# Block-diagonal queries for the attention scores, word-half reads of the split parts, and plain float32 for 256-column products

**Trace summary.** One profiled execution on the slowest core, in us unless ns is written; L12 is line 12 of the kernel. 1 busy time (PEld: TensorE's weight loads), 2 busy tenths in 40 slices (PEclk: granted clock), 3 DMA queues, 4 the chain that ended last, 5 costly groups with the idle time before them and its releaser, 6 DMA issues.

```text
span 59.1 us, 1281 instructions; the slowest of 8 cores (56.2 to 59.1 us)
## 1 busy us (share of the span) xinstructions
PE 49.0 (83%) x439; PEld 33.8 (57%) x439; DVE 42.3 (72%) x150; ACT 29.8 (50%) x62; POOL 34.6 (59%) x53
## 2 busy tenths in 40 slices
PE   4960999998999996999999999994596899999000
PEld 1300787875678563555645653993392777899000
DVE  0600108699999999999949895884999978983430
ACT  0810005669699968767495872589150044522000
POOL 4700785048988999999998079089980084000310
PEclk9999999999999999999999999999999999999995
DMA  0798689899989961000000000000000000000002
GB/s 0 99 201 240 163 204 279 299 316 320 338 294 322 366 266 33 17 0 0 11 0 0 0 0 11 0 6 0 0 0 0 0 6 0 0 0 0 0 0 89
DMA packets 3030, 5.73 MB, mean 97 GB/s; under 512 B 720, under 2 KB 2256, under 8 KB 2640
## 3 DMA queue, kind: packets, MB, share of 16 engines
q1 hardware_dynamic: 2736, 5.39, 30.7%
q10 hardware_dynamic: 288, 0.26, 1.4%
HBM read 5.52 MB, written 0.13 MB: 96 GB/s over the span
## 4 chain that ended last, share of the span: by engine, by line
PE 60%; DVE 16%; DMA 8%; POOL 4%; ACT 3%; issue 3%; POOLq 1%; SPq 1%; DVEq 0%
DMA x_tr<-xT 8%; PE t_bank L651 7%; PE t_bank L527 7%; PE t_bank L645 6%; PE s_bank L697 5%; PE t_bank L750 5%; PE s_bank L667 5%; DVE wd_parts L1043 4%; PE s_bank L750 4%; PE t_bank L536 4%; POOL rms L344 4%; PE s_bank L609 3%; PE s_bank L612 3%; DVE o_tok L1008 2%; PE s_bank L675 2%
## 5 line engine op out<-in xcount | busy, mean ns | idle before, releaser
L932 DVE CUSTOM_DVE_ANT_0 masked<-s_bank,mask_pick 128x128 bf16<-128x128 f32 (+1 forms) x32 | 9.4, 347 | 0.0
L443 ACT ACTIVATE prob<-t_bank 128x384 f32<-128x384 f32 x16 | 7.7, 491 | 3.2 <-PE t_bank L651 2.9
L344 POOL TENSOR_TENSOR rms<-ss,half_power 128x4 f32<-128x4 f32 x4 | 4.3, 1077 | 3.4 <-DVE ss L1003 3.3
L340 POOL TENSOR_TENSOR wu_parts<-wu_sb,wu_parts 128x512 fp32r<-128x512 f32 x4 | 5.4, 1350 | 0.2
L651 PE MATMUL t_bank<-mT,mask_pick 128*128 128x192 bf16 x32 | 5.4, 251 | 0.0
L645 PE MATMUL t_bank<-q_tr,k_tr 64*128 64x128 bf16 x32 | 5.0, 222 | 0.5 <-ACT e_sb L463 0.5
L340 POOL TENSOR_TENSOR wg_parts<-wg_sb,wg_parts 128x512 fp32r<-128x512 f32 x4 | 5.1, 1271 | 0.3
L391 ACT ACTIVATE k_tm<-k_f 128x768 bf16<-128x768 f32 x2 | 1.7, 843 | 6.8 <-DVE k_f L871 6.8
L645 PEld LDWEIGHTS t_bank<-q_tr,k_tr 64*128 64x128 bf16 x32 | 2.7, 93 | 3.2 <-ACT prob L443 1.2
L647 PE MATMUL t_bank<-q_tr,k_tr 64*128 64x64 bf16 x32 | 4.4, 189 | 0.0
L228 DVE TENSOR_TENSOR maxima<-maxima 128x8 f32<-128x8 f32 x8 | 4.0, 505 | 0.1
(11 more groups left out here) (151 smaller groups left out, 136.5 us busy)
## 6 DMA issues: line engine op xcount, KB each, us to landing
wg_sb<-wgT SPq DMA_DIRECT2D x1, 1024.0 KB, 10.7
wu_sb<-wuT SPq DMA_DIRECT2D x1, 1024.0 KB, 13.4
wd_sb<-wdT SPq DMA_DIRECT2D x1, 1024.0 KB, 16.6
x_tr<-xT SPq DMA_DIRECT2D x2, 128.0 KB, 4.4
wv_sb<-wvT SPq DMA_DIRECT2D x1, 256.0 KB, 5.8
wo_sb<-woT SPq DMA_DIRECT2D x1, 256.0 KB, 6.9
wo_by_out<-woN SPq DMA_DIRECT2D x1, 256.0 KB, 7.4
mask_pick<-mask_in SPq DMA_DIRECT2D x1, 192.0 KB, 6.3
```

The source lines that it names most:

```text
L340: nc.gpsimd.tensor_tensor(parts[:, 1, e, cols], raw[:, e, cols], parts[:, 0, e, cols], ALU.subtract).then_inc(low, 1)
L344: nc.gpsimd.tensor_tensor(rms[:, quad], ss[:, quad], half_power[:], ALU.pow).then_inc(rms_ready, 1)
L443: nc.scalar.activation(prob[:, unit // 2, unit % 2].rearrange("p h c -> p (h c)"), st_banks[unit % ST_BANKS][:, 0:2 * MAP], ACT.Exp, scale ...
L932: ins = nc.vector.tensor_tensor_reduce(masked[:, j, cols], s_bank[:, j, cols], mask, 1.0, LOWEST, ALU.add, ALU.max, maxima[:, pair // 2, l ...
```

**Timings so far.**

- median of 3 runs: 61.53 us (60.31 to 61.64)
- the profiled execution: 60.88 us, span of its slowest core 59.1 us
- spans of the eight cores: 56.2 to 59.1 us
- granted TensorE clock: 0.985 to 0.998
- busy in the span: TensorE 49.0 us, VectorE 42.3, GpSimd 34.6, ScalarE 29.8
- chain that ended last: TensorE 60%, VectorE 16%, DMA 8%, GpSimd 4%

**Reference program.**

```python
x = layernorm(x + diff_attn(x))      # 16 heads, two maps of 8 dims each, causal softmax
x = layernorm(x + cross(x, ctx))     # energy of ctx with itself, softmax, applied across x's columns
x = layernorm(x + ffn(x))            # silu(x Wg) * (x Wu), then Wd; hidden 1024
# diff_attn: a = softmax(q k^T / sqrt(8) + causal), per head a[map 0] - lam * a[map 1],
#            o = a v, rms-normalised over the head's 16 columns, * g * (1 - LAMBDA_INIT), then Wo
```

**Modification.** The query tile is stored with zeros between the two maps, so that one 128-row product gives both maps of a head; plain and transposed scores are issued for each head over all rows. High bf16 parts of keys and queries are read as the upper halves of the float32 words instead of being cast into tiles of their own, and the stacking is divided among VectorE, ScalarE and GpSimd by quads and groups of heads. The products with the mixing matrix and the down projection take float32 operands without splitting. Two more products of warm-up run at the start.

```diff
-WARM_UP = 7
+WARM_UP = 9
...
-        k_f = sb("k_f", [P, 2, TB * P])
-        k_r = sb("k_r", [P, 2, TB * P])
-        k_parts = sb("k_parts", [P, 2, 2, TB * P], BF16)
-        q_tm = sb("q_tm", [P, 2, HEADS_HALF, 2, STACK], BF16)
-        k_tm = sb("k_tm", [P, 2, TB, HEADS_HALF, 2, STACK], BF16)
-        q_tr = sb("q_tr", [P, H, OWN], BF16)
+        k_f = sb("k_f", [P, 2, 2, P])
+        k_r = sb("k_r", [P, 2, 2, P])
+        q_tm = sb("q_tm", [P, H, 2, STACK], BF16)
+        k_tm = sb("k_tm", [P, QUADS, TB, 4, 2, STACK], BF16)
+        q_tr = sb("q_tr", [P, H, TB, 2, HALF], BF16)
...
-        mix_parts = sb("mix_parts", [P, 2, TB, T], F32R)
-        wo_parts = sb("wo_parts", [P, 2, EB, E], F32R)
-        x_parts = sb("x_parts", [P, 2, EB, OWN], F32R)
+        mix = sb("mix", [P, TB, T])
+        x_own = sb("x_own", [P, EB, OWN])
...
+            def key_part(quad, n, rows):
+                nc.gpsimd.tensor_copy(key_place(quad, KEY_SLOTS[n]), by_stack(upper(key_rows(rows, quad)), 3)).then_inc(k_stacked[quad], 1)
+
+            def stack_queries(group):
+                nc.gpsimd.tensor_copy(query_place(group, QUERY_SLOTS[0]), by_stack(upper(query_rows(q_f, group)), 3)).then_inc(q_stacked, 1)
+                nc.gpsimd.tensor_copy(query_place(group, QUERY_SLOTS[1]), by_stack(upper(query_rows(q_r, group)), 3)).then_inc(q_stacked, 1)
+                nc.gpsimd.tensor_tensor(query_place(group, QUERY_SLOTS[2]), by_stack(query_rows(q_r, group), 2),
+                                        by_stack(upper(query_rows(q_r, group)), 2), ALU.subtract).then_inc(q_stacked, 1)
+
+            pool.wait_ge(q_stacked, 3)
+            stack_queries(1)
+
+            pool.wait_ge(k_rest, 2)
+            key_part(2, 0, k_f)
+            key_part(2, 1, k_r)
+            pool.wait_ge(q_rest, 2)
+            stack_queries(2)
+            key_part(3, 0, k_f)
+            key_part(3, 1, k_r)
...
-            key_part0(0)
-            key_part1(0)
-            key_part0(1)
+            act.wait_ge(k_out, 1)
+            key_part(0, 0, k_f)
+            act.wait_ge(k_rest, 1)
+            key_part(0, 1, k_r)
+            key_part(1, 0, k_f)
+            key_part(1, 1, k_r)
             keys_out(0)
-            key_part1(1)
             keys_out(1)
+            queries_out(1)
             values_out()
+            keys_out(2)
+            queries_out(2)
...
-            def down_weights_high(j):
-                f = slice(2 * j, 2 * j + 2)
-                nc.scalar.activation(wd_parts[:, 0, f], wd_sb[:, f], ACT.Copy).then_inc(wd_high, 1)
...
-                    for rows in map_rows:
-                        nc.tensor.matmul(bank[rows, 0:P], q_tr[rows, head, early], k_tr[rows, head, 0],
-                                         start=True, stop=False, skip_group_check=True)
-                    for rows in map_rows:
-                        mm = nc.tensor.matmul(bank[rows, P:3 * P], q_tr[rows, head, late],
-                                              k_tr[rows, head].rearrange("p b k -> p (b k)"),
-                                              start=False, stop=True, skip_group_check=True)
+                    nc.tensor.matmul(bank[:, 0:P], q_tr[:, head, 0].rearrange("p m i -> p (m i)"), k_tr[:, head, 0],
+                                     start=True, stop=False, skip_group_check=True)
+                    mm = nc.tensor.matmul(bank[:, P:3 * P], q_tr[:, head, 1].rearrange("p m i -> p (m i)"),
+                                          k_tr[:, head].rearrange("p b k -> p (b k)"),
+                                          start=False, stop=True, skip_group_check=True)
                 mm.then_inc(s_ready, 1)
...
-            def scores_transposed(unit):
-
-                pair, m = divmod(unit, 2)
-                rows = map_rows[m]
-                if unit == 0:
+            def scores_transposed(head):
+
+                if head == 0:
                     pe.wait_ge(kT_out[2], 1)
-                elif unit == 1:
+                elif head == 1:
                     pe.wait_ge(kT_out[3], 1)
-                elif unit == 2:
+                elif head == 2:
                     pe.wait_ge(e_exp, TB)
                 else:
-                    pe.wait_ge(exp_done, unit - ST_BANKS + 1)
-                bank = st_banks[unit % ST_BANKS]
-                for j in range(2):
-                    head = 2 * pair + j
-                    nc.tensor.matmul(bank[:, MAP * j:MAP * j + OWN], k_tr[rows, head, 0], q_tr[rows, head],
-                                     start=(j == 0), stop=False, skip_group_check=True)
-                    nc.tensor.matmul(bank[:, MAP * j + OWN:MAP * j + MAP], k_tr[rows, head, 1], q_tr[rows, head, late],
-                                     start=False, stop=False, skip_group_check=True)
-                pe.wait_ge(mT_out, pair // 2 + 1)
-                for j in range(2):
-                    mm = nc.tensor.matmul(bank[:, MAP * j:MAP * j + MAP], pick[:, 2 * (pair % 2) + j], mT[:, pair // 2 % 2, m],
-                                          start=False, stop=True, skip_group_check=True)
-                mm.then_inc(st_ready, 1)
...
-                matmuls(mixed_banks[e][:, 0:T], [(wo_parts[:, w_part, a, blk(e)], mix_parts[:, a_part, a])
-                                                 for a_part, w_part in PART_PAIRS for a in range(EB)]).then_inc(mixed_ready, 1)
+                pe.wait_ge(loaded["wo_by_out"], 16)
+                matmuls(mixed_banks[e][:, 0:T], [(wo_by_out[:, a, blk(e)], mix[:, a]) for a in range(EB)]).then_inc(mixed_ready, 1)
...
-                pe.wait_ge(h_high, j + 1)
-                if j < FB // 2 - 1:
-                    pe.wait_ge(wd_low, j + 1)
-                else:
-                    pe.wait_ge(wd_last_low, 1)
-                for n, (h_part, w_part) in enumerate(PART_PAIRS):
-                    if h_part == 1:
-                        if between is not None:
-                            hidden_transposed(between)
-                        pe.wait_ge(h_low, j + 1)
-                    for f in (2 * j, 2 * j + 1):
-                        mm = add(u_bank[:, 0:E], hT[:, h_part, f], wd_parts[:, w_part, f],
-                                 stop=(n == len(PART_PAIRS) - 1 and f == FB - 1))
+                if j == 0:
+                    pe.wait_ge(loaded["wd"], 16)
+                pe.wait_ge(hT_out, j + 1)
+                for f in (2 * j, 2 * j + 1):
+                    if f % 2 and between is not None:
+                        hidden_transposed(between)
+                    mm = add(u_bank[:, 0:E], hT[:, f], wd_sb[:, f], stop=(f == FB - 1))
...
+            project_keys(0)
+            project_queries(0)
+            project_keys(1)
             pe.wait_ge(ident_bf_made, 1)
-            project_context()
-            project_v(0, 0)
             keys_transposed(0)
+            project_queries(1)
             queries_transposed(0)
             keys_transposed(1)
+            project_v(0, 0)
             project_v(0, 1)
             pe.wait_ge(loaded["mask"], 16)
             scores(0)
             project_v(1, 0)
             project_v(1, 1)
+            queries_transposed(1)
             scores(1)
+            project_context()
+            scores(2)
             keys_transposed(2)
-            scores(2)
-            queries_transposed(1)
+            queries_transposed(2)
...
-                nc.vector.tensor_tensor(k_r[:, half], k_f[:, half], k_parts[:, half, 0], ALU.subtract).then_inc(k_rest, 1)
-                dve.wait_ge(k_rest, half + 1)
-
-            def key_part2(half):
-                nc.vector.tensor_tensor(part_of(k_tm, half, KEY_SLOTS[2]), by_stack(k_r, half, 2),
-                                        by_stack(k_parts[:, :, 1], half, 2), ALU.subtract).then_inc(k_part2, 1)
-
-            def queries_out(half):
-                dve.wait_ge(qT_ready, half + 1)
-                nc.vector.tensor_copy(q_tr[:, HEADS_HALF * half:HEADS_HALF * half + HEADS_HALF].rearrange("p u t -> p (u t)"),
-                                      qT_banks[half].bitcast(BF16)).then_inc(qT_out[half], 1)
+                dve.wait_ge(k_out, half + 1)
+                nc.vector.tensor_tensor(k_r[:, half], k_f[:, half], upper(k_f[:, half]), ALU.subtract).then_inc(k_rest, 1)
+
+            def key_part2(quad):
+                dve.wait_ge(k_rest, quad // 2 + 1)
+                nc.vector.tensor_tensor(key_place(quad, KEY_SLOTS[2]), by_stack(key_rows(k_r, quad), 2),
+                                        by_stack(upper(key_rows(k_r, quad)), 2), ALU.subtract).then_inc(k_stacked[quad], 1)
+
+            def query_rest(half):
+                dve.wait_ge(q_out, half + 1)
+                nc.vector.tensor_tensor(q_r[:, half], q_f[:, half], upper(q_f[:, half]), ALU.subtract).then_inc(q_rest, 1)
+
+            def stack_queries(group):
+                nc.vector.tensor_copy(query_place(group, QUERY_SLOTS[0]), by_stack(upper(query_rows(q_f, group)), 3)).then_inc(q_stacked, 1)
...
```

(114 more changed lines are left out.)

77 lines of the change are left out of this document (31 added, 46 removed).

**Forecast.** TensorE bounds the attention stage, VectorE close behind, so score savings count only until VectorE binds. Terms -0.9 - 1.2 + 0.8 = -1.3 us, plus perhaps 0.3 us saved, gave 59.9 us, between 58.0 and 61.7 us.

**Outcome.** Slower: a run takes 1.2% more time than it did.

| | before | after |
|---|---|---|
| median, runs | 60.97 us, 4 (60.31 to 61.64) | 61.18 us, 4 (60.89 to 61.23) |
| ratio after / before | | 1.0124, 95% interval 1.0075 to 1.0173 |
| profiled execution | 60.88 us | 61.23 us |
| slowest core's span; median of the eight cores | 59.1; 57.6 us | 59.3; 57.7 us |
| TensorE, VectorE, GpSimd, ScalarE busy | 49.0, 42.3, 34.6, 29.8 us | 47.0, 38.6, 30.4, 26.1 us |

In some executions of either kernel a core or a die runs at another pace and the time is longer; ratios and single times leave such runs out (of the kernel before, 60.31 and 60.40 us remain), so the ratio is not that of the two medians.

What follows compares the result with a forecast made beforehand.

Steps and rivals of the forecast that it cites:

- VectorE and GpSimd meeting less often: Whole kernel: fewer meetings of the two engines perhaps save 0.3 us, beyond the summed -1.3 us.
- The stage ends 0.9 us earlier: Attention stage: last maxima about 1.5 us later, then four exponentials and one V product replace 5.6 us of TensorE work.
- Cheaper scores: Scores on TensorE: 128-row heads avoid switching between 64 and 128 rows, saving 3.2 us, some 1 us more in plain scores.
- The first scores 1.3 us earlier: Start of attention stage: first scores some 1.3 us earlier, with casts and stacks spread over three engines.
- Splitting wd off VectorE: Behind the attention stage: 3.41 us of splitting wd leaves VectorE, which held back the low half of u by 1.2 us.
- The stop of 1.23 us: Hidden products before the change: the weight load at 46.01 idled 1.23 us, as splitting wd held back u's low half.
- Down products 0.8 us longer: Down projection: eight plain float32 products take 3.7 us against 2.9 us for 24 three-part ones, +0.8 us in the open.
- The two terms together: Behind the attention stage: -1.2 us from splitting wd leaving VectorE and +0.8 us from the down products.
- The rival named: Attention stage: GpSimd delivers second-half keys and queries late, VectorE's maxima wait 2 us, time 62.2 us; no separate chance given.

**Why the prediction was wrong.**

The forecast was 59.9 us from 61.53 us: 1.3 us less by the sum and 0.3 us more from VectorE and GpSimd meeting less often, with 0.58 for faster by over 2%. The kernel became slower, 1.2% (0.75% to 1.7%), within 2% of before.

**The main cause.** VectorE's queue sets the pace of the changed attention stage, so what the scores save on TensorE does not reach its end. From the first score product to the last inverse norms the stage takes 25.7 us instead of 23.8 us on the typical core, although TensorE is busy 2.5 us less up to the third product with V (18.1 instead of 20.6 us). The last row maximum, on VectorE, comes 16.4 us behind the first score product instead of 13.2 us, and what follows it is only 1.3 us shorter. With the late row maxima taken over half their columns, 2.2 us less work on VectorE, the stage became 0.9 us shorter in the changed kernel and not at all in the kernel before. The second and smaller limit is the order of ScalarE's queue. Its copy of the cross-attention projections was placed behind the third key copy and a query copy and ran at 20.51 us instead of 16.69 us. The energy product waited for it (1.80 us idle on TensorE), and behind it, in order, the first transposed scores. With that one copy put first again the stage took 25.1 to 25.3 us where the clock stayed up, 0.5 to 0.6 us less, and 59.58 us were timed, ratio 0.987 (0.978 to 0.996); about 1 us of the timed 1.6 us between the two changed kernels is not found in the stage and lies ahead of it on the slowest cores. With both edits the stage takes 24.06 us.

**The stage ends 0.9 us earlier: this step failed.** On the slowest core the inverse norms on GpSimd started at 39.16 instead of 38.50 us, 0.66 us late, of which 0.26 us is the later start of the projections. The forecast had two parts: the last row maxima come 1.5 us later, and what follows them shrinks by 2.4 us, as only four exponentials and one product with V are left instead of 5.6 us of TensorE work. The first part came out nearly so: 29.79 instead of 27.97 us, 1.8 us late, or 1.6 us counted from the first projection. Its terms were less exact. One residual was moved, not two, so the moved operations take 2.5 us of VectorE's queue instead of 2.9 us, and VectorE waited 0.67 us for the second pair's scores and 0.67 us around the energy product, waits that the forecast did not have. The second part failed: from the last maximum to the last inverse norms it took 9.37 instead of 10.53 us, 1.2 us less and not 2.4 us. The rows of that stretch, before and after (its length; busy time of TensorE, weight loads, VectorE, ScalarE, GpSimd, instructions in brackets; granted clock, DMA share, GB/s):

```profile
27.97:38.50 10.53, 10.46 (x137) 6.50 (x126) 8.40 (x28) 6.71 (x19) 7.03 (x8) 1.00 0.01 3
29.79:39.16 9.37, 8.65 (x94) 5.67 (x93) 8.19 (x27) 6.32 (x18) 6.30 (x8) 1.00 0.01 2
```

TensorE had only 1.8 us less to do there (8.65 instead of 10.46 us), and VectorE, with products to copy out, the mixing operands and the combination of the maps, 0.2 us less (8.19 instead of 8.40 us). The forecast implied 8.1 us for the whole stretch (10.5 less 2.4), less than either engine's own work. It had counted 5.6 us of TensorE work before where the trace has 7.7 us from the last maximum to the third product with V, and four exponentials and one product with V behind it, where both kernels have eight and two.

**Cheaper scores: right.** A transposed unit was to fall from 0.54 us by 0.2 us; it took 0.33 us. With only the score products put back to 64 rows, TensorE was busy 3.8 us more in the stage and the last statistics came 2.1 us later, so the saving is real and about half of it reaches the end. The Trainium skill, in TensorEngine Tiling (Array Packing), Key Properties, says that a change of tiling mode drains TensorE; the traces agree, with 0.11 us more for the first product behind each change, which the 128-row unit does not pay.

**The first scores 1.3 us earlier: right, but soon lost.** They came 1.1 us earlier on the slowest core (13.48 instead of 14.58 us). The second pair did not: 16.24 instead of 16.16 us, as its queries were copied on VectorE behind the first pair's maxima, a residual and a key part, and TensorE idled 1.27 us.

**Splitting wd off VectorE: right in kind.** The stop of 1.23 us went, and the hidden products ended at 50.98 instead of 51.38 us although they began behind a stage 0.64 us late: 1.0 us gained where 1.2 us was forecast.

**Down products 0.8 us longer: mis-sized.** From the end of the hidden products to the last statistics it took 3.95 instead of 3.41 us, so 0.54 us. One 256-column float32 product took 0.43 us in a run of ten records; the forecast took 0.46 us from two that stood alone. The two terms together were forecast at -0.4 us and measured -0.5 us, so what went wrong went wrong in the attention stage.

**VectorE and GpSimd meeting less often, 0.3 us: right for the small maxima subtractions** (3.1 us for eight instead of 4.1 us). A small VectorE operation behind them, `neg_lambda`, took 1.23 us instead of 0.15 us in one such meeting on seven cores. It cost next to nothing: on the eighth core, where it took 0.15 us, the last inverse norms came 25.66 us behind the first score product, against 25.72 to 25.77 us on the four cores that otherwise ran alike.

**The rival named, GpSimd late with the second half of keys and queries: not it.** Its last key part was done at 18.06 us, the key transposes ran at 18.99 us, and the wait that followed was for ScalarE.

**What stays open.** On the slowest core the last statistics start 0.14 us later than before, the profiled executions differ by 0.35 us and the timed runs by 0.7 us. The output store took 1.9 to 2.1 us instead of 1.7 us on six cores, but not on the slowest, and the first product now needs the key weights, issued second on ScalarE's queue (first product at up to 6.27 us instead of 5.86 us). Neither was tried by itself. Nor were the moved VectorE operations put back, so that they are the load is read from VectorE's queue and not shown by a run. The first exponential comes 3.6 us later behind the first score product than before; the copy put first gave back 1.8 us of that, and the rest, with the context projections now behind the second pair's scores, was not tried.

**What to carry to other kernels.**

When the busiest engine of a tuned kernel gets cheaper work, add up what the next engine has to do from each wait to the end of the stage: here 8.65 us on TensorE and 8.2 us on VectorE were left behind the last maxima, and the forecast had 8.1 us for both together. Then walk every in-order queue again from the first wait; one ScalarE copy two places too late cost another 0.5 to 0.6 us, behind an idle time of 2.19 us. Test a suspected bound by shortening it in both kernels: 2.2 us off VectorE, worth nothing before and 0.9 us after, says that the bound has moved. And measure a stage from a mark inside the kernel. The start of the first score product differed by up to 2.7 us between the cores of one execution, more than the whole stage changed, while the stage behind it repeated within 0.1 us on most cores.

**What the hardware showed besides.**

**A clock that falls behind idle time, at times.** On core 2 of the changed kernel TensorE's granted clock fell to half, 1.2 of 2.4 GHz, behind the stretch in which it waited, busy 0.94 and 1.26 of 2 us (columns: stretch and length; busy time of TensorE, weight loads, VectorE, ScalarE, GpSimd; granted clock, DMA share, GB/s). On the same core before, busy 1.49 to 2.00 of every 2 us, it stayed at 1.00. It also stayed at 1.00 on core 0 of the changed kernel, busy 0.60 of 2 us from 19 to 21 us, so such a wait does not always do it.

```profile
17.00:19.00 2.00, 0.94 (x15) 0.74 (x12) 2.00 (x11) 1.95 (x3) 1.81 (x5) 1.00 0.97 332
19.00:21.00 2.00, 1.26 (x6) 0.77 (x6) 1.54 (x10) 0.68 (x2) 1.92 (x3) 0.99 0.98 344
21.00:23.00 2.00, 2.00 (x13) 1.34 (x12) 2.00 (x8) 0.91 (x3) 1.92 (x3) 0.50 0.32 123
23.00:25.00 2.00, 1.78 (x12) 1.00 (x11) 1.28 (x10) 1.73 (x8) 1.72 (x3) 0.65 0.01 4
```

It cost 0.2 us there: from the start of ScalarE's `qkx` to the last inverse norms 18.86 us, against 18.54 to 18.65 us on the six cores without such a fall. With `qkx` copied first, where it fell later, it cost 0.65 us: from the first exponential to the last `o_tok`, cores with a mean clock of 0.97 took 19.3 us, the others 18.7 us.

**The same products at two speeds at a granted clock of 1.00.** The first eight projection records took 2.05 us on core 0 and 1.13 us on core 3 of the changed kernel, behind idle times of 1.35 and 1.50 us. In the kernel before the first key projection took 2.08 us on four cores and 1.16 us on three, and the first score product came 8.7 to 8.9 us behind the first projection on those four, 7.3 to 7.7 us on those three. The granted clock of the records does not show this, and no run explains it.

**A VectorE operation on one element per partition, held for 1.23 us.** The timelines of VectorE and, below, GpSimd (core 0, changed kernel):

```profile
30.44 1.23 DVE L963 SCALAR_TENSOR_TENSOR neg_lambda<-lam_e 128x1 f32<-128x1 f32 x1
```

```profile
30.39 1.27 POOL L343 TENSOR_TENSOR wu_parts<-wu_sb,wu_parts 128x512 fp32r<-128x512 f32 x1
```

On core 4, where the GpSimd operation starts only at the end of it, it took 0.15 us:

```profile
28.56 0.15 DVE L963 SCALAR_TENSOR_TENSOR neg_lambda<-lam_e 128x1 f32<-128x1 f32 x1
```

```profile
28.71 1.27 POOL L343 TENSOR_TENSOR wu_parts<-wu_sb,wu_parts 128x512 fp32r<-128x512 f32 x1
```

It took 0.15 us in the kernel before too, and on core 0 ends with GpSimd's 1.27 us operation, at 31.67 and 31.66 us. The Trainium skill, in SBUF — State Buffer, under "SBUF: two separate sides", has a port pair that VectorE operations with two inputs from SBUF and GpSimd operations that read SBUF take in turn, for a whole instruction; by that rule, the trace agrees. The next operation, `pv_sb`, which reads PSUM, took its usual 0.42 us beside the following GpSimd operation. At the end of the stage the hold cost less than 0.15 us.
